# Expert layers: the router's product in column tiles, the norm shared by two engines, lists of 64 places, and the first weights split during routing

## What was changed

In `route`: half of each chunk's tiles are normalised on ScalarE, with an offset that GpSimd forms. The router's weights are padded to 32 columns, and each of a chunk's four tiles gets its own 32 columns of the array, so that one transpose brings a chunk back. The weights of the first two experts are loaded here; their bounds are taken on VectorE before the logits, their high parts made on ScalarE and their low parts on GpSimd. Lists have 64 places in 8 blocks, so a one-hot has half the elements and a list twice the matmuls, each on half of the array's columns. In `experts`: the first group's preparation is gone, the transposed rows have two buffers, five lists come first (`FIRST_LISTS`, before four), the sixth after the first up product, the last two inside the loop (`LATE_LIST` is 6). `DVE_TILES` is 2, `PLACES` 64, `COLS` 32.

```diff
@@ route: VectorE @@
+                nc.vector.tensor_scalar(minus_mean[:, part], aggr[:, part, 0], -1.0, None, ALU.mult).then_inc(mean_turned, 1)
 
             def normalise(n):
                 dve.wait_ge(rstd_ready, n + 1)
-                for t in range(n * CT, (n + 1) * CT):
+                for t in range(n * CT, n * CT + DVE_TILES):
...
+            dve.wait_ge(up_in, 16)
+            nc.vector.tensor_reduce(first, g.wup[:, :, :].rearrange("p c f -> p (c f)"), AX_X, ALU.max,
+                                    apply_absolute_value=True).then_inc(maxima_part, 1)
...
+            dve.wait_ge(down_in, 48 * PER_GROUP)
+            for m in range(PER_GROUP):
+                nc.vector.tensor_reduce(g.maxima[:, m, 1:2], g.wdown[:, m].rearrange("p f d -> p (f d)"), AX_X, ALU.max,
+                                        apply_absolute_value=True).then_inc(bounded, 1)
...
             dve.wait_ge(routed, PARTS)
...
+            link(nc.vector.tensor_scalar(shifted_pos[:, :, :], pos[:, :, :], (1 - PLACES) / 2, PLACES * 1.5 * 2.0 ** 23, ALU.add, ALU.add))
+            link(nc.vector.tensor_scalar(hi[:, :, :], shifted_pos[:, :, :], -PLACES * 1.5 * 2.0 ** 23, 1 / PLACES, ALU.add, ALU.mult))
+            link(nc.vector.scalar_tensor_tensor(g.place[:, :, :], hi[:, :, :], -float(PLACES), pos[:, :, :], ALU.mult, ALU.add))
...
@@ route: GpSimd @@
+                nc.gpsimd.tensor_tensor(offset[:, part], minus_mean[:, part], rstd[:, part], ALU.mult).then_inc(offset_ready, 1)
+
+            pool.wait_ge(up_high, 1)
+            nc.gpsimd.tensor_tensor(g.wup_lo[:, :, :], g.wup[:, :, :], g.wup_hi[:, :, :].bitcast(F32), ALU.subtract)
+            for m in range(PER_GROUP):
+                pool.wait_ge(down_scaled, m + 1)
+                pool.wait_ge(down_high, m + 1)
+                nc.gpsimd.tensor_tensor(g.wd_lo[:, m], wd_scaled[:, m], g.wd_hi[:, m], ALU.subtract)
@@ route: ScalarE @@
+            def normalise(n):
+                act.wait_ge(chunk_in[n], 16)
+                act.wait_ge(offset_ready, n + 1)
+                for t in range(n * CT + DVE_TILES, (n + 1) * CT):
+                    last = nc.scalar.activation(rows[:, t, 0:DIM], x[:, t, :], ACT.Identity, bias=offset[:, t:t + 1], scale=rstd[:, t:t + 1])
+                last.then_inc(act_xn_ready, 1)
...
+            for m in range(PER_GROUP):
+                nc.scalar.activation(wd_scaled[:, m], g.wdown[:, m], ACT.Copy, scale=g.scale[:, m, 1:2]).then_inc(down_scaled, 1)
+                nc.scalar.activation(g.wd_hi[:, m], g.wdown[:, m], ACT.Copy, scale=g.scale[:, m, 1:2]).then_inc(down_high, 1)
@@ route: TensorE @@
                 for c in range(KC):
-                    last = nc.tensor.matmul(psE[0:EXPERTS, slot], wr[:, c, :], xT[:, slot, :, c, :], start=c == 0, stop=c == KC - 1)
+                    for k in range(CT):
+                        last = nc.tensor.matmul(products(n)[k * COLS:(k + 1) * COLS, :], wr[:, c, :], xT[:, n % 2, k, c, :],
+                                                start=c == 0, stop=c == KC - 1, skip_group_check=True)
...
+                nc.tensor.transpose(psR[:, n * CT:(n + 1) * CT, :].rearrange("p k e -> p (k e)"), by_expert[:, n % 2, :],
+                                    g.ident[:, :]).then_inc(routed, 1)
@@ experts: VectorE @@
-                nc.vector.tensor_tensor(onehot[:, e % 2], g.place[:, e, :].unsqueeze(1).broadcast_to([P, P, TILES]),
+                nc.vector.tensor_tensor(onehot[:, e % 2], g.place[:, e, :].unsqueeze(1).broadcast_to([P, PLACES, TILES]),
                                         g.numbers[:, :, :], ALU.is_equal).then_inc(onehot_ready, 1)
...
             make_index(FIRST_LISTS - 1)
-            low_up(0)
             low_rows(0)
-            bound(0)
-            bound(1)
-            compare(4)
             compare(5)
-            dve.wait_ge(ones_ready, 4)
-            scales(0)
-            make_index(4)
+            split(0, range(0, 3))
+            low_rows(1)
+            split(0, range(3, FB))
             make_index(5)
-            low_rows(1)
-            scales(1)
-            split(0, range(FB))
-            compare(6)
-            compare(7)
-            low_down(0)
-            make_index(6)
-            make_index(7)
@@ experts: TensorE @@
                 for t in range(TILES):
-                    last = nc.tensor.matmul(psI[:, e % 2, 0:2 * EC].rearrange("p (v k) -> p v k", v=2), onehot[:, e % 2, :, t],
-                                            g.values[:, :, e, t, :], start=t == 0, stop=t == TILES - 1)
+                    for h in range(P // PLACES):
+                        half = slice(h * PLACES, (h + 1) * PLACES)
+                        last = nc.tensor.matmul(psI[half, e % 2, 0:2 * EC].rearrange("p (v k) -> p v k", v=2), onehot[:, e % 2, :, t],
+                                                g.values[:, :, h * EC:(h + 1) * EC, e, t], start=t == 0, stop=t == TILES - 1,
+                                                skip_group_check=True)
...
             for e in range(FIRST_LISTS):
                 make_list(e)
             take(0)
-            up(0)
-            sum_bounds(0)
-            make_list(4)
+            up(0, range(0, 4))
+            take(1)
+            up(0, range(4, FB))
             make_list(5)
-            take(1)
-            sum_bounds(1)
             up(1)
-            make_list(6)
-            make_list(7)
             take(2)
             down(0)
             for e in range(1, EXPERTS):
                 if e + 1 < EXPERTS:
                     sum_bounds(e + 1)
                     up(e + 1)
+                if LATE_LIST + e - 1 < EXPERTS:
+                    make_list(LATE_LIST + e - 1)
```

More of the change, by code:

```diff
@@ L1695, in route @@
         PARTS = TILES // CT
+        BOUNDS = 504
+        DVE_TILES = 2
+        COLS = 32
         x = sb("x", [P, TILES, DIM])
@@ L1769, in route @@
         rows_out = sem("rows_out")
+        pad_ready = sem("pad_ready")
+        up_in = sem("up_in")
+        bias_in = sem("bias_in")
+        down_in = sem("down_in")
+        maxima_part = sem("maxima_part")
+        bounded = sem("bounded")
+        bounds_summed = sem("bounds_summed")
+        unit_ready = sem("unit_ready")
+        scaled = sem("scaled")
+        up_high = sem("up_high")
+        down_scaled = sem("down_scaled")
+        down_high = sem("down_high")
         copied = sem("copied")
@@ L1817, in _ @@
             last.then_inc(const_ready, 1)
+            nc.vector.memset(g.wdown[:, :, FB - 1, :], 0.0).then_inc(pad_ready, 1)
+            nc.vector.memset(g.bup[:, FB - 1, :], 0.0).then_inc(pad_ready, 1)
+            nc.vector.memset(g.ones[:, :], 1.0)
+            nc.vector.memset(g.least[:, :, 0:1], 1 / A_MAX)
+            nc.vector.memset(g.least[:, :, 1:2], 1e-30)
             statistics(0)
@@ L1826, in _ @@
             link = chain(dve, step_done)
+            first = g.maxima[:, 0, 0:1]
+            dve.wait_ge(up_in, 16)
+            nc.vector.tensor_reduce(first, g.wup[:, :, :].rearrange("p c f -> p (c f)"), AX_X, ALU.max,
+                                    apply_absolute_value=True).then_inc(maxima_part, 1)
+            dve.wait_ge(bias_in, 32)
+            nc.vector.tensor_reduce(g.bias_max[:, :], g.bup[:, :, 0], AX_X, ALU.max, apply_absolute_value=True).then_inc(maxima_part, 1)
+            dve.wait_ge(maxima_part, 2)
+            nc.vector.scalar_tensor_tensor(first, first, KC * DIM ** 0.5, g.bias_max[:, :], ALU.mult, ALU.add).then_inc(maxima_part, 1)
+            dve.wait_ge(down_in, 48 * PER_GROUP)
+            for m in range(PER_GROUP):
+                nc.vector.tensor_reduce(g.maxima[:, m, 1:2], g.wdown[:, m].rearrange("p f d -> p (f d)"), AX_X, ALU.max,
+                                        apply_absolute_value=True).then_inc(bounded, 1)
+            dve.wait_ge(maxima_part, 3)
+            for m in range(1, PER_GROUP):
+                nc.vector.tensor_copy(g.maxima[:, m, 0:1], first).then_inc(bounded, 1)
             dve.wait_ge(routed, PARTS)
-            link(nc.vector.tensor_tensor(logit[:, :, :], psR[:, :, :], br[:, :].unsqueeze(1).broadcast_to([P, TILES, EXPERTS]), ALU.add))
+            link(nc.vector.tensor_tensor(logit[:, :, :], psR[:, :, 0:EXPERTS], br[:, :].unsqueeze(1).broadcast_to([P, TILES, EXPERTS]), ALU.add))
             link(nc.vector.tensor_reduce(top[:, :], logit[:, :, :], AX_X, ALU.max))
             nc.vector.tensor_tensor(logit[:, :, :], logit[:, :, :], top[:, :].unsqueeze(2).broadcast_to([P, TILES, EXPERTS]), ALU.subtract).then_inc(shifted, 1)
+            dve.wait_ge(bounds_summed, 1)
+            pair = slice(0, PER_GROUP)
+            sums = psC[:, BOUNDS:BOUNDS + 2 * PER_GROUP].rearrange("p (m v) -> p m v", v=2)
+            nc.vector.scalar_tensor_tensor(g.unit[:, pair, :], sums, 1.01 / A_MAX, g.least[:, pair, :], ALU.mult, ALU.max).then_inc(unit_ready, 1)
+            dve.wait_ge(unit_ready, 1)
```

(92 more changed lines are left out.)

195 lines of the change are left out of this document (109 added, 86 removed).

## The computation

```python
def _L0_ffn_ref(x, Wr, br, W_up, b_up, W_down, b_down):
    E, GS = 8, 2                          # experts, experts that share one W_up
    k = n_tok // E                        # 512 tokens for each expert
    Sm = softmax(xf @ Wr + br, axis=-1)
    G_t, idx_t = jax.lax.top_k(Sm.T, k)
    G, idx = G_t.T, idx_t.T
    tokens = xf[idx]
    Wu, bu = W_up[group], b_up[group]     # group = expert // GS
    mid = silu(einsum('keh,ehf->kef', tokens, Wu) + bu)       # f = 682
    out = einsum('kef,efh->keh', mid, W_down) + b_down
    return zeros_like(xf).at[idx].add(G[..., None] * out)

x = x + 0.5 * _L0_ffn_ref(_layernorm(x), ...)
x = x + _L0_attn_ref(_layernorm(x), ...)
x = x + 0.5 * _L0_ffn_ref(_layernorm(x), ...)
x = x + 0.5 * _L1_ffn_ref(_layernorm(x), ...)
x = x + _L1_attn_ref(_layernorm(x), ...)
x = x + 0.5 * _L1_ffn_ref(_layernorm(x), ...)
```

## Where the time went without the edit

| | us |
|---|---|
| median of 3 runs (3445.84 to 3448.58) | 3447.37 |
| the profiled execution, its own time | 3449.43 |
| its span in the trace | 3447.6 |
| TensorE / VectorE busy over the span | 3097.1 (90%) / 2603.3 (76%) |
| ScalarE / GpSimd busy over the span | 2138.3 (62%) / 1074.1 (31%) |
| 0 to 41.2, first router and norm: TensorE / VectorE / ScalarE busy | 28.27 / 26.36 / 13.98 |
| 41.2 to 92, search and places: TensorE / VectorE busy | 7.51 / 39.48 |
| 169 to 190, an expert in the middle: TensorE / VectorE busy | 21.00 / 16.32 |

### Profiler output for the unedited kernel

The page is one execution under the profiler, slowest core; times in us unless marked ns, Lnnn a source line. Parts: engine busy times, 40 slices in busy tenths (PEclk is TensorE's granted clock), DMA queues, the critical chain, the costliest instruction groups (busy, mean ns, idle before and its releaser), DMA issues. The chain is left out here.

```text
span 3447.6 us, 111726 instructions
## 1 busy us (share of the span) xinstructions
PE 3097.1 (90%) x44818; PEld 1899.2 (55%) x44820; DVE 2603.3 (76%) x5536; ACT 2138.3 (62%) x3231; POOL 1074.1 (31%) x1362
## 2 busy tenths in 40 slices
PE   4795899999999999999999999999994796888969
PEld 1574555555655555655555565555551575644536
DVE  7784878888688788777888868878866784466665
ACT  2231678878588788767887858878862232275533
POOL 1532433333333333343333333333321533300014
PEclk7797999999999999999999999999996798999989
DMA  4433000000000000000000000000003433000001
GB/s 156 122 61 63 1 3 3 2 2 4 15 3 2 2 3 2 3 15 3 3 2 2 4 3 3 2 2 3 2 4 108 116 67 89 1 1 1 0 1 49
DMA packets 74542, 79.55 MB, mean 23 GB/s; under 512 B 14608, under 2 KB 69312, under 8 KB 74304
## 3 DMA queue, kind: packets, MB, share of 16 engines
q1 hardware_dynamic: 53696, 57.42, 5.2%
q0 software_dynamic: 12288, 17.05, 3.1%
q10 hardware_dynamic: 8384, 2.67, 0.4%
HBM read 51.68 MB, written 29.62 MB: 24 GB/s over the span
## 5 line engine op out<-in xcount | busy, mean ns | idle before, releaser
L1068 PE MATMUL at_logits<-at_k_hi,at_q_hi 128*128 128x512 f16 x2048 | 780.9, 381 | 28.7 <-issue 15.6
L939 ACT ACTIVATE at_p_full<-at_logits,at_nmax,at_iscale 128x1024 f32<-128x1024 f32 x512 | 617.1, 1205 | 303.4 <-DVE at_nmax L672 296.9
L1068 PE MATMUL at_logits<-at_k_lo,at_q_hi 128*128 128x512 f16 x2048 | 776.5, 379 | 0.0
L1068 PE MATMUL at_logits<-at_k_hi,at_q_lo 128*128 128x512 f16 x2048 | 776.3, 379 | 0.0
L879 POOL TENSOR_TENSOR at_q_lo<-at_q_full,at_q_hi 128x256 f16<-128x256 f32 x512 | 344.6, 673 | 1161.1 <-DVE at_q_hi L661 1156.7
L685 DVE SCALAR_TENSOR_TENSOR at_p_lo<-at_p_full,at_rsum,at_p_hi 128x1024 f16<-128x1024 f32 x512 | 657.0, 1283 | 9.5 <-ACT at_p_hi L945 6.6
L945 ACT ACTIVATE at_p_hi<-at_p_full,at_rsum 128x1024 f16<-128x1024 f32 x512 | 597.0, 1166 | 11.8 <-DVE at_rsum L680 11.8
L949 ACT COPY at_a<-at_mixed 128x512 f32 (+1 forms) x1024 | 544.2, 586 | 14.0 <-PE at_mixed L1084 14.0
L667 DVE TENSOR_REDUCE at_top<-at_logits 128x1 f32<-128x512 f32 x512 | 353.2, 690 | 212.0 <-PE at_logits L1068 175.8
L1080 PEld LDWEIGHTS at_mixed<-at_wp_hi,at_p_hi 64*128 64x128 f16 x8192 | 358.3, 95 | 236.3 <-ACT at_a L949 185.8
L1080 PE MATMUL at_mixed<-at_wp_hi,at_p_hi 64*128 64x64 f16 x8192 | 418.5, 191 | 15.5 <-ACT at_a L949 12.3
(11 more groups left out here) (299 smaller groups left out, 4615.4 us busy)
## 6 DMA issues: line engine op xcount, KB each, us to landing
moe_x_wdown<-in_W_down SPq DMA_DIRECT2D x16, 640.0 KB
rows_scratch<-moe_r_rows SPq DMA_DIRECT2D x2, 4224.0 KB, 14.5
moe_x_wup<-in_W_up SPq DMA_DIRECT2D x8, 682.0 KB, 5.2
moe_r_x<-in_x SPq DMA_DIRECT2D x8, 512.0 KB, 10.7
at_x<-x_scratch SPq DMA_DIRECT2D x4, 1024.0 KB, 5.4
x_scratch<-at_x SPq DMA_DIRECT2D x32, 128.0 KB, 1.7
moe_r_x<-x_scratch SPq DMA_DIRECT2D x8, 512.0 KB, 11.4
last_x_residual<-x_scratch SPq DMA_DIRECT2D x8, 512.0 KB, 9.8
```

The source lines that it names most:

```text
L939: nc.scalar.activation(p_full[:, slot % 2, :], psL[:, slot % 2, :], ACT.Exp, bias=nmax[:, slot:slot + 1], scale=iscale[:, 0:1], accum_out= ...
L1068: last = nc.tensor.matmul(psL[:, slot % 2, keys], left[:, slot, c, :], right[:, c, keys], start=k == 0, stop=k == 5)
```

## Expected

VectorE idle behind TensorE in the router's stage and TensorE starved early in the expert stage were taken as the limits: -8.5, -15 and -0.5 make 24 us per layer, -48 less a few for waits: 3402 us, range 3391 to 3424.

## Timing with the edit

The kernel needs nearly the same time, 0.18% more.

The changed kernel takes 3454.86 us (median of 20 runs, 3451.31 to 3460.55) where the kernel before takes 3449.30 (20 runs, 3445.77 to 3451.74). The ratio is 1.0018, with a 95% interval of 1.0011 to 1.0025. The profiled execution took 3455.16 us with a span of 3453.4; the kernel before had a span of 3447.6.

The account below looks back on a forecast made before the run.

Parts of the forecast that it names:

- the lists of 64 places: Expert stage: one-hots halved; the two late lists come back as TensorE work at 2.1 us each, within the -15 us.
- The threshold search: Between logits and first mask: claimed to stay as it is, with no term in the sum.
- the router: Router's stage: TensorE's part shortened and half the normalisation taken off VectorE, so logits start 8.5 us earlier per layer.
- TensorE's idle time in the expert stage: Start of the expert stage: idle 10.2, 1.9 and 5.8 us; first down product some 19 us earlier, -15 us.
- the idle time of VectorE: Router's stage: VectorE idles 9.90 us until TensorE has turned the last logits; first weights are reduced there, some 5.4 us.
- The way named for the slower side: Per layer: lists 16 us more, late weights 9, slowed search 3; 28 us outweigh the 24, ending at 3455 us.
- the hold-up of the search: Threshold search, slower case: GpSimd working beside it slows it by a guessed 3 us per layer.
- weights that land late: Slower case: a guessed 9 us per layer for weights that arrive late.
- Slower: Whole kernel: a time above the kernel before, chance 0.04.
- a time within 0.2%: Whole kernel: a time within 0.2% of the kernel before, chance 0.03.

## Looking back

### Why the prediction was wrong

The forecast was 3402 us, 48 less than before; the kernel took 3454.86, and the kernel before 3449.30.

**The main cause is the lists of 64 places.** With 128 places put back and nothing else changed the kernel took 3431.51 us: 23.3 less than the changed kernel and 0.5% faster than the one before. The forecast halved the one-hots on VectorE, which was right (1.22 us instead of 2.28), put the two lists moved into the loop back at 2.1 us each, the old price of a list, and let the other six cost nothing more than before. That step failed. A list of 64 places has 64 pairs of weight load and matmul instead of 32, and a pair cost 57 ns instead of 65, so that a list took 3.6 to 3.8 us and the eight of a layer 29.1 instead of 16.6. Five of them stood ahead of the first product: it started 4.2 us later than before although the one-hots were ready sooner. The two late ones cost 3.7 and 3.8 us, and TensorE ran behind each of them at its lower clock for a while: eight transposes took 1.97 us instead of 1.03. Behind a list of 128 places in the loop they took 1.07.

**The threshold search was said to stay as it is, and grew by 6.5 us in the first layer and 7.1 in the second.** GpSimd's three subtractions ran beside it, and each held one comparison of VectorE for 2.6 us instead of 0.48. That is nearly all of the 7.2 us that the router had won. With the subtractions in 32 pieces, and nothing else changed, the kernel took 3444.47 us, 10.4 less.

**TensorE's idle time in the expert stage was taken as time at its end.** The forecast added up 17.9 us of it, had the first down product start some 19 us earlier for it, took off 4 for the late lists, and put 15 us at the end of the layer. That step failed as well. Counted from the first one-hot, the first down product started 1.9 us earlier in the changed kernel, and 9.2 with 128 places and the subtractions in pieces. The last 5.8 us of the sum could not move it: they are a wait of TensorE for output rows of VectorE that ends at 157.63, behind the first down product at 146.86. That wait did go, and with 128 places and the subtractions in pieces expert 0 was finished 16 us sooner after the first one-hot (8.7 in the changed kernel). But 13 of these were given back in the loop over the other experts: 4.3 for the two late lists, 6 because TensorE idled 7.2 us there instead of 1.1, and 3 at the lower clock behind its longest waits. Before, TensorE hardly waited in the loop; that its late start had hidden VectorE's and ScalarE's preparation of the next experts is the reading that fits. Part of it is the order on VectorE: with the one-hots of the two late lists also moved behind the next expert's scales, which they had stood ahead of, the kernel took 3409.48 us, 11 less than without that move. TensorE's two longest waits, 2.35 and 2.15 us for hidden values, fell to 0.15 and nothing, and the loop gave back 6 us instead of 13.

**Right were the router and the idle time of VectorE.** The forecast had the logits 8.5 us earlier, and they came 7.2 earlier in one layer and 8.1 in the other. In the kernel before, with the router's half alone, 15.7 us were won in all (3434.40), where two times 8.5 are 17.

**The way named for the slower side was the right one, and its time of 3455 us was met, but not by its sum.** It priced the lists at 4.2 us (measured 3.6 to 3.8) and the hold-up of the search at 3 us a layer (6.5), and added a guess of 9 for weights that land late, which did not happen: their low parts were ready at 48.4 us, 68 us ahead of the first product. A loss in the loop, which it did not name, stood in that place, so that the time was met by luck. Slower was given a chance of 4% and a time within 0.2% one of 3%; the measured 0.18%, with its interval of 0.11 to 0.25%, lies on the line between them. What decided it was the price of a pair with half the columns, for which no row of the kernel before had an answer, and which the forecast should have left open instead of taking the cheap end of it.

By the runs, of the 53 us between forecast and result the lists explain 23, the search 10, the two together 1 more, and the place of the late one-hots, measured only on top of the other two, 11 to 15. The 4 to 8 that are left were not traced further; a wait of 1.2 us for the bounds that comes three times in the first layer is among them.

### What to carry to other kernels

Halving the columns of a stationary operand doubles the matmuls, and where few columns move (8 here) the pair of load and matmul sets the price: count pairs, and take the measured price of a pair (57 ns against 65 here), not half of it. Work that is moved into another engine's idle time is free only if it does not hold up a neighbour: where GpSimd runs beside a serial chain on VectorE, what counts is the length of its single instruction. Before idle time is added up as a gain, look on which side of the event that is to come sooner each piece of it lies. And a start that comes earlier is worth only what the loop behind it can keep up with; look for what was hidden behind the late start, and order the in-order engine so that the values others wait for come first.

### What was not expected of the hardware

A pair with 64 columns and 8 moving columns cost 57 ns, one with 128 columns 65: nearly the same for half of the array. A list of 64 places took 3.56 us where the granted clock was 0.50, and 3.69 at 1.00 (in the kernel with the subtractions in pieces); one of 128 places took 2.18 us at 0.50 and 2.14 at 1.00 (with 128 places put back). So the pair's price did not follow TensorE's clock. The Trainium skill has two sentences that bear on it: its page “TensorE: Matmul & The Clock Gate”, section “Weight-path perf modes — Fast Weight Load (FWL) and DoubleRow”, says that the fast load of weights is on for 128 weights that are not FP32, and its page “TensorEngine Tiling (Array Packing)”, section “Restrictions”, that column tiling turns it off. The two prices agree with that; no run here took the fast load away from 128 columns to show it as the cause.

TensorE was fully busy with a list of 64 places, and yet the transposes and first down products right behind it ran at the lower clock (transposes 1.97 us, down products 0.42 instead of 0.27; granted clock 0.81 over the stretch from 189 to 207 us). Behind lists of 128 places at the same spot they did not. What the rows show ahead of each of these falls is a list of 64 pairs without a gap in it. The half columns are not needed for it: in the kernel before, two lists of 128 places stood in a row at two spots, 64 pairs in 4.1 us, and the transposes behind them took 1.68 and 1.95 us.

```profile
123.30 4.09 PE L2292 MATMUL moe_x_psI<-moe_values,moe_x_onehot 128*128 128x8 bf16 x64
127.24 1.68 PE L2302 MATMUL moe_x_psT<-ident,moe_x_rows 128*128 128x128 f32 x8
```

With only the router's half of the change in the kernel before, the transposes behind the first such pair of lists took 1.95 us and behind the second 1.07, so 64 pairs in a row did not bring the slow transposes every time.

Left open: the rest of the program behind the second layer (from the first row normalised there), which the change does not touch, took 552.6 us instead of 556.5, and 551.9 to 552.8 in the four other kernels that make the early split, but 557.0 in the one with the router's half alone. Without these 3.9 us the change would have lost nearly 10.
